# Attention plus graph convolution: when GpSimd builds the adjacency mask, and how filler work is dealt over a batch's 48 units

### What does this kernel compute?

```python
h = jnp.maximum(_layernorm(x, axis=-1), 0.0)
q = _split_heads(h @ Wq + bq); k = _split_heads(h @ Wk + bk); v = _split_heads(h @ Wv + bv)   # 12 heads of 32
scores = jnp.einsum('bhqd,bhkd->bhqk', q, k) / jnp.sqrt(HD)
scores = jnp.where(adj_e > 0, scores + beta * adj_e, -9e15)
probs = jax.nn.softmax(scores, axis=-1)
x = x + jnp.einsum('bhqk,bhkd->bhqd', probs, v)
# the second layer, a two-step graph convolution on x, is a phase of its own behind this one
```

### Which lines change?

The mask's first operation waits for `z_ready`, that is, until all four normalises of the next batch's x are done. All lists of unit numbers are dealt anew: thirteen units instead of twelve are moved by VectorE, and each filler gets other units. The rest makes it possible for a list to hold the same unit twice.

```diff
-        DVE_UNITS = [2, 5, 15, 19, 23, 27, 31, 33, 34, 38, 42, 46]
+        DVE_UNITS = [0, 3, 10, 12, 16, 20, 22, 26, 30, 33, 36, 40, 46]
...
-        QK_STEPS = {1: [0, 1, 2, 3, 4, 5], 2: [8, 9, 10, 12, 13, 14], 0: [27, 28, 30, 32, 33, 34]}
-        OUT_STEPS = [5, 6, 7, 10]
-        STATS_STEPS, AGGR_STEPS = [20, 20, 20, 21], [20, 20, 22, 22]
-        Z_STEPS = [24, 24, 24, 24]
-        HT_STEPS = [25, 26, 27]
-        V_STEPS = [31, 33, 34, 36, 37, 38, 41, 42, 43, 44, 45, 46]
+        QK_STEPS = {1: [0, 1, 2, 4, 5, 6], 2: [13, 14, 16, 17, 18, 20], 0: [25, 26, 28, 29, 30, 32]}
+        OUT_STEPS = [6, 8, 9, 10]
+        STATS_STEPS, AGGR_STEPS = [16, 17, 17, 18], [18, 18, 18, 18]
+        Z_STEPS = [20, 20, 21, 21]
+        HT_STEPS = [22, 22, 24]
+        V_STEPS = [33, 34, 36, 37, 38, 40, 41, 42, 44, 45, 46, 46]
+
+        def items_at(steps, n):
+
+            return [k for k, step in enumerate(steps) if step == n]
...
                 pool.tensor_tensor(rstd[:, :], var_eps[:, :], minus_half[:, :], ALU.pow
                                    ).then_inc(rstd_ready, 1)
 
+                pool.wait_ge(z_ready, c * R + R)
                 pool.wait_ge(adj_in, c * 16 + 16)
...
-                        if n in HT_STEPS:
-                            ch = HT_STEPS.index(n)
+                        for ch in items_at(HT_STEPS, n):
...
-                        if n in V_STEPS:
-                            r, ch = divmod(V_STEPS.index(n), C)
+                        for k in items_at(V_STEPS, n):
+                            r, ch = divmod(k, C)
```

More of the change, by code:

```diff
@@ L482, in body @@
                     if nxt:
-                        if n - 1 in HT_STEPS:
-                            relu_h(b + 1, HT_STEPS.index(n - 1))
+                        for ch in items_at(HT_STEPS, n - 1):
+                            relu_h(b + 1, ch)
                         for m in range(2):
@@ L598, in body @@
                                 normalise(c, 1 - par, r)
-                        if n - 2 in HT_STEPS:
-                            split_h(c, HT_STEPS.index(n - 2))
+                        for ch in items_at(HT_STEPS, n - 2):
+                            split_h(c, ch)
                         for m in range(2):
```

### What does the profiler show before the change?

The page is one execution under the profiler, slowest core; times in us unless marked ns, Lnnn a source line. Parts: engine busy times, 40 slices in busy tenths (PEclk is TensorE's granted clock), DMA queues, the critical chain, the costliest instruction groups (busy, mean ns, idle before and its releaser), DMA issues.

```text
span 2572.7 us, 59823 instructions
## 1 busy us (share of the span) xinstructions
PE 2396.1 (93%) x19446; PEld 2160.0 (84%) x19446; DVE 1871.4 (73%) x4503; ACT 1422.0 (55%) x3174; POOL 1049.5 (41%) x1085
## 2 busy tenths in 40 slices
PE   6788998999998999999799999999999999999998
PEld 5677786777777777778699999998999989999997
DVE  4877676777767677677677867778677776777866
ACT  4677786888877788888633233332333323334232
POOL 2222022222212222211155646556465564655646
PEclk9999999999999999999899999999999999999999
DMA  5354443554543565454401101011010110100100
GB/s 147 74 126 122 117 115 84 141 134 115 141 121 74 121 141 127 122 139 127 120 17 40 44 17 42 26 43 41 17 42 25 41 43 17 42 25 32 52 1 25
DMA packets 115246, 195.75 MB, mean 76 GB/s; under 512 B 18160, under 2 KB 55536, under 8 KB 114928
## 3 DMA queue, kind: packets, MB, share of 16 engines
q1 hardware_dynamic: 114928, 191.70, 28.8%
HBM read 65.80 MB, written 25.17 MB: 35 GB/s over the span
## 4 chain that ended last, share of the span: by engine, by line
PE 32%; POOL 7%; issue 6%; DVE 4%; ACT 1%; POOLq 0%; DVEq 0%; ACTq 0%
PE b_ps_rows L990 15%; PE b_ps_mixed L1023 10%; PE b_ps_u L977 4%; DVE b_z L1158 2%; PE b_ps_t L963 2%; POOL b_rows L902 2%; PE b_ps_t L1007 1%; POOL z_or_y L894 1%; POOL z_or_y L896 1%; POOL b_at_diag L880 1%; POOL b_rstd_m L887 1%; DVE adj_or_delta L1189 1%; POOL b_rstd_x L858 0%; PE b_ps_u L982 0%; ACT b_h_hi L1070 0%
## 5 line engine op out<-in xcount | busy, mean ns | idle before, releaser
L500 ACT ACTIVATE a_probs<-a_probs,a_neg_max 128x512 f32<-128x512 f32 x768 | 551.3, 719 | 144.0 <-DVE a_neg_max L616 142.5
L374 PE MATMUL a_ps_probs_t<-a_ident,a_probs 128*128 128x128 f32 x3072 | 467.9, 275 | 9.0 <-ACT a_probs_t L493 8.2
L374 PEld LDWEIGHTS a_ps_probs_t<-a_ident,a_probs 128*128 128x128 f32 x3072 | 383.7, 142 | 92.3 <-ACT a_probs_t L493 14.4
L990 PE MATMUL b_ps_rows<-b_w_hi,b_h_lo 128*128 128x384 f32 x1152 | 404.1, 351 | 8.8 <-DVE b_full L1211 7.6
L493 ACT ACTIVATE a_probs_t<-a_ps_probs_t 128x512 f32<-128x512 f32 x576 | 341.1, 592 | 112.4 <-PE a_ps_probs_t L374 103.2
L363 PE MATMUL a_ps_scores<-a_stack 128*128 128x512 f32 x768 | 342.9, 447 | 54.4 <-DVE a_neg_max L616 23.1
L990 PE MATMUL b_ps_rows<-b_w_hi,b_h_hi 128*128 128x384 f32 x1152 | 388.0, 337 | 0.0
L990 PE MATMUL b_ps_rows<-b_w_lo,b_h_hi 128*128 128x384 f32 x1152 | 387.9, 337 | 0.0
L902 POOL TENSOR_TENSOR b_rows<-b_full,b_rows 128x384 fp32r<-128x384 f32 x256 | 266.8, 1042 | 278.9 <-ACT b_rows L1094 277.5
L616 DVE CUSTOM_DVE_ANT_0 a_probs<-a_ps_scores,a_neg_adj_odd 128x512 f32<-128x512 f32 x384 | 262.3, 687 | 140.8 <-PE a_ps_scores L363 137.0
L616 DVE CUSTOM_DVE_ANT_0 a_probs<-a_ps_scores,neg_adj_or_x 128x512 f32<-128x512 f32 x384 | 262.7, 686 | 126.1 <-PE a_ps_scores L363 123.8
(11 more groups left out here) (143 smaller groups left out, 4842.1 us busy)
## 6 DMA issues: line engine op xcount, KB each, us to landing
a_stack<-a_qk_src SPq DMA_DIRECT2D x768, 128.0 KB, 2.6
adj_or_delta<-in_adj_dram SPq DMA_DIRECT2D x16, 1024.0 KB, 9.6
x_dram<-a_x SPq DMA_DIRECT2D x64, 192.0 KB, 2.0
out_dram<-z_or_y SPq DMA_DIRECT2D x64, 192.0 KB, 2.2
b_adj_even<-in_adj_dram SPq DMA_DIRECT2D x8, 1024.0 KB, 5.1
b_adj_odd<-in_adj_dram SPq DMA_DIRECT2D x8, 1024.0 KB, 7.1
x_or_own<-in_x_dram SPq DMA_DIRECT2D x8, 768.0 KB, 4.6
a_x_odd<-in_x_dram SPq DMA_DIRECT2D x8, 768.0 KB, 4.6
```

Of the source, the lines that this page charges most:

```text
L374: last = nc.tensor.transpose(ps_probs_t[u % 2][:, cols(k)], probs[:, u % 4, cols(k)], ident[:, :])
L500: act.activation(probs[:, n % 4, :], probs[:, n % 4, :], ACT.Exp, scale=-1.0, bias=neg_max[:, n:n + 1], accum_out=row_sum[:, par, r, h:h + ...
L990: last = nc.tensor.matmul(ps_rows[k % 2][:, 0:D], h_part[a][:, c, cols(r)], w_part[b][:, l, m, c, :], start=(c == 0 and n == 0), stop=(c = ...
```

### How fast was the old version?

| | us |
|---|---|
| median of three runs (lowest, highest) | 2572.47 (2557.49, 2580.82) |
| span of the profiled execution (one of such runs) | 2572.7 |
| TensorE, VectorE, ScalarE, GpSimd busy | 2396.1, 1871.4, 1422.0, 1049.5 |
| attention phase ends, about | 1260 |
| from one batch's layer norm on GpSimd to the next | 85.6, 80.3, 83.3, 71.5, 85.6, 71.9, 74.6, 72.0, 74.5, 81.3, 76.0, 72.7, 77.6, 72.0 |
| first mask operation (L299), mean | 7.1 |
| normalise (L540), one of four: median, longest | 0.48, 7.30 |
| time that TensorE's transposes of z (L326) waited for the normalise, 6 times | 49.2 |
| time that VectorE's statistics (L528) waited for the load of x, 15 times | 25.8 |

### What was expected?

TensorE, with 69.4 us of work in a 71.9 us batch, was taken to bound the attention phase unless a wait opens. Minus 48 and plus 90 us left plus 42, shaded to plus 33: 2605 us, range 2550 to 2645 us.

### What happened to the run time?

Change in run time: +3.2%.

| | before | changed |
|---|---|---|
| median, us (lowest to highest), runs made together | 2566.1 (2557.5 to 2580.8) | 2653.2 (2648.3 to 2657.4) |
| ratio, 95% interval | | 1.0315 (1.0267 to 1.0363) |
| span of the profiled execution | 2572.7 | 2651.1 |
| second phase of the kernel, from 1262 us and 1338 us to the end | 1311 | 1313 |

A forecast was written before the change was run, and what follows sets the result against it.

The forecast's parts named there:

- The direction: Whole kernel: slower by over 1%, chance 0.58; within 1%, 0.27; faster by over 1%, 0.15.
- the two waits: Around unit 16: VectorE stands about 7.5 us for the next x, TensorE 2.7 us for group 1's last copy.
- the gain: Attention phase: five of fifteen batches lose their long normalise beside the first mask operation, minus 48 us.
- the cost: Attention phase: with the new deal a batch takes 78 us instead of 72, fifteen times, plus 90 us.
- the discount for working ahead: Attention phase: TensorE may work ahead by a unit or two, so plus 42 us becomes plus 33 us.
- holding the mask back should end the long normalises: minus 48 us: Five attention batches exceeded neighbours of 72 to 74.5 us by 11, 11, 9, 8 and 9 us; that excess goes.
- VectorE waits for x, 18.9 us after the split: plus 6 us a batch, plus 90 us: Attention batch: x lands 18.9 us after group 1's split, then 59 us of TensorE work: 78 us instead of 72.
- I shade that to plus 33 us, since TensorE may work ahead: Attention phase: the net plus 42 us is lowered to plus 33 us for TensorE's lead of a unit or two.

### Why was the prediction wrong?

The change does two things: GpSimd's adjacency mask waits until VectorE has normalised the next x, and the filler of a batch is dealt anew over its 48 units. The kernel went from 2566 to 2653 us, ratio 1.0315 (1.0267 to 1.0363). The prediction said slower, 2605 us with a range of 2550 to 2645 us. The direction and the two waits held; the clock was left out of the sum. The time lies above the range because all three terms were off, each the same way: the gain by 21 us, the cost by 17 us, and the discount for working ahead by 9 us.

**The main cause.** In the new deal unit 16 wants group 1's stack copies (for TensorE's scores) and the next x (for VectorE's statistics), and SyncE starts on both only after the split of group 1, VectorE's last step on these projections, which now stands in unit 8. From that split to x in SBUF took 19 us, as before; VectorE arrives after 10 us and stood for 9.1 us a batch (1.7 us in the kernel before). TensorE stood for 3.3 us for the last copy, 2.3 us behind VectorE, and 1.5 us at the transposes of z. Against the kernel that has the mask's wait alone (2545.6 us), a batch grew by 6.8 us (81.6 against 74.8 us): 4.7 us of it is TensorE without work, and 2.1 us is the same matmuls taking longer at half clock behind those stops. Two runs show that both deliveries bind: with the layer norm put back to its old units the wait for x was gone and the kernel still took 2610 us, with 3.3 us a batch spent on the copies; with the first 16 units put back the copies' wait fell to 0.4 us and the kernel took 2617 us, with 5.5 us a batch spent on x. With the old first 16 units and the load of x issued early, it came down to 2582 us.

**Step "holding the mask back should end the long normalises: minus 48 us".** It ended them (longest 485 ns against 7.3 us), but is worth 27 us: the mask's wait alone gave 2545.6 us against 2572.3 us, ratio 0.9891 (0.9846 to 0.9936). The term had been taken as the excess of five batches over their best neighbours of 72 and 74.5 us. With the wait the neighbours were no longer that good. At each turn of the loop TensorE is without work for about 3 us, and it ran at half clock after five of six turns, where it had done so after two of six. By the sum the six batches with a turn would have taken 452 us; they took 466 us, and these 14 us are two thirds of the 21 us that are missing. Why more turns fell was not settled: one execution of each kernel was profiled, and it may be chance.

**Step "VectorE waits for x, 18.9 us after the split: plus 6 us a batch, plus 90 us".** The 18.9 us held (19.05 us in the batch read, 18.4 to 20.1 us in fourteen), and so did TensorE's wait for the last copy (2.7 us said, 3.3 us measured). The wait for x was put at 7.5 us and was 8.9 to 9.1 us: the prediction took 11 us, counted from the split's start, from 18.9 us, counted from its end, and from its end VectorE was there after 10.2 us. But the 90 us came from the length of a batch, 18.9 us and then 59 us of TensorE's work, 78 us in all: the 69.4 us of work in a batch and 8.6 us without. Measured were 81.6 us, 72.9 us busy and 8.7 us without work. So the time without work came out in its sum, in part by luck, as its pieces were not forecast one by one. What was mis-sized is the work: it was priced at full clock and took 3.5 us longer. Of that, 2.1 us a batch, about 30 us in all, came with the deal, and 1.4 us was there with the mask's wait alone. The prediction quoted a mean granted clock of 0.94 in a long batch of the kernel before, without pricing it.

**Step "I shade that to plus 33 us, since TensorE may work ahead".** TensorE did work ahead, by 4.6 us, between its first two stops, but at half clock for most of it, and the lead did not shorten the batch, since what came behind hung on VectorE. Without the shading the sum would have been 2614 us; the rest of the way to 2653 us is the 21 us of the mask's term and the 17 us of the deal's, which came to 107 us (2653 against 2546 us).

**The port.** The Trainium skill, page "SBUF — State Buffer", section "Who interferes with whom", says that VectorE's tensor_scalar in a two-port mode and a GpSimd operation exclude each other for a whole instruction, and that the one issued first wins. By that rule, the traces agree: without the mask's wait, in the new deal, a pair of normalises took 7.4 us beside a mask operation of 7.1 us that had started 0.3 us sooner, and the next pair 6.0 us, while an operation of VectorE that reads PSUM took its usual 0.68 us in between; that kernel took 2849.5 us in its one run, 196 us more than with the wait. In the kernel before, the meeting happened in five batches of fifteen. There the mask started at most 1.3 us behind the reciprocal root; in the other ten it waited for 1.4 us or more, in eight of them for the adjacency. In the new deal without the wait it started at once behind the reciprocal root in every batch between 72 and 1170 us, so the new deal needs the wait.

What stays open: the new places of the v projections and of VectorE's PSUM moves were not undone alone, and no run had both deliveries in time, so the 36 us between 2582 and 2546 us are put down to the copies' 3.2 us a batch by the trace and not by a run. A batch is 2.1 us longer between these two, which makes 31 us.

### What carries over to other kernels?

Before filler is spread evenly, list for each unit what it takes from a DMA, and count back from there to the instruction that lets the DMA be issued: evenness in work can pull a consumer ahead of its data and thin the stretch that hid the transfer. Moving one of two transfers forward can move the wait to the other when both fill the same DMA engines (8 us less here, 2.5 us more there), so look at the second before pricing the first. And price a stop of TensorE with the half-clock stretch that may follow it (2.1 us a batch here), not by its length alone.

### What did the runs show of the hardware that was not expected?

- A stop of about 3 us left TensorE at full clock in some cases and at half clock in others. After the turn of the loop at 588 us of the kernel before, it did 84 matmuls in 10 us at 1.00; after the one at 859 us with the mask's wait alone, 75 at a mean of 0.84. In both, the 6.7 us before the pause were fully busy at full clock. The length of the pause did not decide it: one of 2.85 us kept full clock in the kernel before and one of 2.85 us lost it with the mask's wait alone, where one of 3.22 us kept it. The Trainium skill's page "TensorE: Matmul & The Clock Gate", section "HAM oscillation — how this bites in real kernels", describes a kernel whose every tile waits for a DMA and starts slow again. The changed kernel's batches look like it: in the one read, a stop of 3.26 us for a DMA and then 0.50, and a mean of 0.92 to 0.96 in all of them.
- Without the mask's wait in the new deal, the mask's first operation of 7.1 us did not only delay the pair of normalises beside it (7.4 us). The pair after it took 6.0 us beside the mask's next two operations. In the kernel before, with all four normalises in one unit, there was one such meeting (8.47 us for four). VectorE was busy for 65.5 us a batch instead of 53.7 us, so the two meetings cost it 12 us.
- With a load of 768 KB beside the 16 copies of 128 KB, TensorE waited for the last of them for 5.8 us a batch and not 3.3 us.
